# A graph network's node parts: finished in pieces beside the visits instead of in stops between them, with scaling in one operation per three tiles

**Profiler page.** How to read it: one execution, slowest core, us unless ns; L and a number is a source line. 1 busy time by engine, 2 the same in 40 slices (tenths; PEclk the granted TensorE clock), 3 DMA queues, 4 the chain that set the end, 5 groups by cost and what they waited for, 6 DMA issues and landing times.

```text
span 4133.6 us, 69534 instructions
## 1 busy us (share of the span) xinstructions
PE 2531.2 (61%) x13352; PEld 2004.4 (48%) x13353; DVE 2371.8 (57%) x7510; ACT 1448.9 (35%) x2878; POOL 2979.2 (72%) x3145
## 2 busy tenths in 40 slices
PE   4766666667666666666666666666665444444444
PEld 3555554555455555555555445454544343443434
DVE  6776656666676566566667577676764223332323
ACT  3554434444453444444445355454541000000000
POOL 5777777776577777777567777777745777777776
PEclk7998878787897887778888799898986555555556
DMA  4222222222122222222222232323221222221221
GB/s 104 58 58 63 57 63 58 61 58 56 46 58 58 62 58 63 58 62 58 47 55 58 64 83 57 89 58 84 57 61 50 53 53 56 53 57 52 56 53 49
DMA packets 124239, 248.26 MB, mean 60 GB/s; under 512 B 51726, under 2 KB 69883, under 8 KB 124100
## 3 DMA queue, kind: packets, MB, share of 16 engines
q0 software_dynamic: 100352, 221.38, 22.7%
q10 hardware_dynamic: 23052, 24.22, 1.8%
q1 hardware_dynamic: 696, 1.20, 0.1%
HBM read 226.47 MB, written 20.12 MB: 60 GB/s over the span
## 4 chain that ended last, share of the span: by engine, by line
POOL 57%; issue 23%; DMA 7%; PE 4%; DVE 4%; DVEq 3%; SPq 1%; ACT 1%; ACTq 1%; POOLq 0%
POOL ring L347 57%; DMA ring<-xtab,idx_gat 4%; DMA ring<-gtab,idx_rel 2%; SPq L312 1%; DVEq L949 1%; PE bank L586 1%; PE bank L627 1%; PE bank L615 1%; DMA gtab<-gmsg 1%; DVE acc L982 1%; PE bank L657 0%; DVE nmax_q L941 0%; ACT gmsg L471 0%; PE bank L538 0%; ACTq L259 0%
## 5 line engine op out<-in xcount | busy, mean ns | idle before, releaser
L347 POOL DMA_INDIRECT ring<-xtab,idx_gat x2352 | 2229.3, 948 | 819.8 <-issue 639.7
L347 POOL DMA_INDIRECT ring<-gtab,idx_rel x784 | 742.4, 947 | 314.8 <-issue 219.9
L586 PE MATMUL bank<-ring,pe_w 128*128 x5184 | 900.0, 327 | 89.6 <-ACT pe_w L427 44.4
L586 PEld LDWEIGHTS bank<-ring,pe_w 128*128 128x128 f32 x5184 | 771.2, 228 | 233.8 <-issue 231.0
L574 PE MATMUL bank<-ident,lmask 128*128 128x128 f32 x2592 | 482.8, 315 | 524.3 <-DVE lmask L924 521.8
L586 PE MATMUL bank<-ring,lmask 128*128 x1728 | 422.2, 424 | 543.3 <-DVE lmask L1106 543.2
L580 PE MATMUL bank<-ident,pt 128*128 128x128 f32 x2592 | 491.6, 320 | 334.3 <-ACT fade L422 187.4
L415 ACT ACTIVATE relu<-bank,ad_q 128x512 f32<-128x512 f32 x648 | 445.3, 687 | 701.7 <-PE bank L574 698.2
L586 PEld LDWEIGHTS bank<-ring,lmask 128*128 128x128 f32 x1728 | 366.1, 313 | 599.6 <-issue 598.2
L574 PEld LDWEIGHTS bank<-ident,lmask 128*128 128x128 f32 x2592 | 315.0, 156 | 681.2 <-DVE lmask L924 679.8
L427 ACT COPY pe_w<-bank 128x512 f32<-128x512 f32 x648 | 379.3, 585 | 707.7 <-PE bank L580 656.0
(11 more groups left out here) (168 smaller groups left out, 1057.0 us busy)
## 6 DMA issues: line engine op xcount, KB each, us to landing
ring<-xtab,idx_gat POOLq DMA_INDIRECT x2352
gtab<-gmsg ACTq DMA_DIRECT2D x25, 512.0 KB, 2.9
ring<-gtab,idx_rel POOLq DMA_INDIRECT x784
xtab<-stage ACTq DMA_DIRECT2D x6, 423.0 KB, 4.5
xtab<-stage ACTq DMA_DIRECT2D x6, 352.5 KB, 4.3
x_nm<-in_x_dram ACTq DMA_DIRECT2D x2, 768.0 KB, 6.0
out_dram<-x_nm ACTq DMA_DIRECT2D x2, 384.0 KB
out_dram<-x_nm ACTq DMA_DIRECT2D x2, 320.0 KB
```

Of the source, the lines that this page charges most:

```text
L347: pool.indirect_dma_start(ring[:, g % RING, j, 0:width], None, table, bass.IndirectOffsetOnAxis(idx[:, g, j:j + 1], 0)).then_inc(s_row[g % ...
L586: last = pe.matmul(bank[:, 0:width], lhsT=weights[:, b, j, :], rhs=ring_flat[:, bass.ds(slot * (J * RW) + j * RW, width)], start=(j == 0), ...
```

**Starting point.**

| what | value |
|---|---|
| median of 3 runs | 4137.46 us (4136.22 to 4138.06) |
| profiled execution, its own time | 4135.41 us |
| its span in the profile | 4133.6 us |
| busy: POOL / PE / DVE / ACT | 2979.2 / 2531.2 / 2371.8 / 1448.9 us |
| gathers on POOL, attention layers | 2352, mean 948 ns |
| gathers on POOL, relational layer | 784, mean 947 ns |
| idle time of POOL before one gather, inside a layer | 0.30 us |
| chain of work that ended last, by engine | POOL 57%, issue 23%, DMA 7% |

**Task.**

```python
def _gat_layer(h, src, dst, Ws, Wd, a_s, a_d, bias):
    xs = (h @ Ws).reshape(N, H, C);  xd = (h @ Wd).reshape(N, H, C)
    alpha_s = jnp.sum(xs * a_s, axis=-1);  alpha_d = jnp.sum(xd * a_d, axis=-1)
    e = leaky_relu(alpha_s[src] + alpha_d[dst], 0.2)
    ex = jnp.exp(e - segment_max(e, dst)[dst])
    alpha = ex / (segment_sum(ex, dst)[dst] + EPS)
    return segment_sum(xs[src] * alpha[:, :, None], dst).reshape(N, H * C) + bias
# three such layers, relu between them; then
x = layernorm(x + gat)
xw = jnp.einsum('ni,rio->rno', x, W)
msg = xw[rel, src] + bias_term[rel]
gate = sigmoid(sum(msg * gate_weight[rel], -1) + gate_bias[rel])
x = layernorm(x + relu(segment_sum(msg * gate[:, None], dst) + x @ loop_weight))
```

**Patch.** The parts 0 to 3 no longer stop the visits. The body behind each part's loop (in the third layer two bodies, and behind part 3 always two, the layer's last) is written out, and after each of its visits a `beside(k)` issues one piece of the finishing work on each engine. The last part is still finished in a stop at the layer's end. The scaling takes one multiplication per group of up to three tiles, by reciprocals spread over heads. The relation bias comes into the message banks by a matmul of a row of ones, ahead of the message matmul and into the same bank; ScalarE and VectorE scale by the gate straight from PSUM. At least three bodies lie between the ends of parts.

```diff
+LATE = PARTS - 1
-BODIES = (G * (N // W + 1) + Q - 1) // Q + 8
+BODIES = (G * (N // W + 1) + Q - 1) // Q + 16
+        def n_beside(l):
+            return 1 if l < L - 1 else 2
+        def plain_bodies(ends, n_early, l, m):
+            return ends[m - 1] + n_beside(l) if m else 1, ends[m] if m < LATE - 1 else n_early
...
 (TensorE)
+            def table_beside(l, m, k):
+                first, second = groups_of(m)
+                if k == 0 and m >= 1:
                     targets(l * PARTS + m, PART_TILES[m - 1], ps_part[1])
+                elif k == 1:
+                    turned(l, *first)
+                elif k == 3:
+                    turned(l, *second)
+                elif k == 4:
+                    part_rows(l, first[0])
+                elif k == 5:
+                    part_rows(l, second[0])
...
+            def messages(m, t):
+                for n, q in enumerate((1, 0)):
+                    if t > T_AT[m]:
+                        pe.wait_ge(s_gm, 2 * t + n - 1)
+                    elif q == 1:
+                        pe.wait_ge(s_gz, m + 1)
+                    half = slice(q * NREL // 2, (q + 1) * NREL // 2)
+                    pe.matmul(ps_part[q][:], lhsT=one_row[:], rhs=relb_bc[0:1, q * 512:(q + 1) * 512], start=True, stop=False)
+                    pe.matmul(ps_part[q][:], lhsT=h_fm[:, t * P:(t + 1) * P],
+                              rhs=wr_sb[:, half, :].rearrange("p r o -> p (r o)"), start=False, stop=True).then_inc(s_m, 1)
...
+            def relation_beside(m, s, k):
+                first, second = groups_of(m)
+                if s == 0 and k == 1:
+                    messages_taken(T_AT[m])
+                    node_group(*first)
+                elif s == 0 and k == 2:
+                    node_group(*second)
+                elif s == 0 and k == 6:
+                    x1_turned(*first)
+                    x1_turned(*second)
+                elif s == 1 and k == 0:
+                    gates(m)
+                elif s == 1 and 2 <= k < Q and k - 2 < PART_TILES[m]:
+                    messages(m, T_AT[m] + k - 2)
...
-                for m in range(PARTS):
-                    with pe.Fori(ends[m - 1] if m else 1, ends[m] if m < PARTS - 1 else n_bodies - 1) as i:
+                for m in range(LATE):
+                    with pe.Fori(*plain_bodies(ends, n_early, l, m)) as i:
                         visits(Q, base + i * Q, codes(pe, ENG.PE, i, -LAG_SUM, Q))
-                    if m < PARTS - 1:
-                        part(l, m)
+                    for s in range(2 if m == LATE - 1 else n_beside(l)):
+                        i = body_beside(ends, n_early, m, s)
...
+                        visits(Q, at, code[0:Q], more=more, beside=beside)
...
 (VectorE)
-                for n, t, k in groups_of(m):
-                    for i in range(t * H, (t + k) * H):
-                        last = dve.scalar_tensor_tensor(acc_w[:, i, 0:D], acc_w[:, i, 0:D], rden[:, i:i + 1], mask_lc,
-                                                        ALU.mult, ALU.mult)
-                    last.then_inc(s_done, 1)
+                dve.tensor_tensor(rden_h[:, 0:cols], rden[:, w].unsqueeze(2).to_broadcast([P, cols, H]),
+                                  head_m[:].unsqueeze(1).to_broadcast([P, cols, H]), ALU.mult)
+            def scaled(m, t, k):
+                w = slice(t * H, (t + k) * H)
+                sums = acc_w[:, w, 0:D].rearrange("p w (h c) -> p w h c", h=H)
+                dve.tensor_tensor(sums, sums, rden_h[:, w.start - W_AT[m]:w.stop - W_AT[m]].unsqueeze(3)
+                                  .to_broadcast([P, k * H, H, C]), ALU.mult).then_inc(s_done, 1)
...
-                    for q in range(2):
-                        dve.wait_ge(s_m, 2 * t + q + 1)
-                        dve.tensor_tensor(gmsg[:, b, q * 512:(q + 1) * 512], ps_part[q][:],
-                                          relb_bc[:, q * 512:(q + 1) * 512], ALU.add).then_inc(s_mu, 1)
...
 (ScalarE)
+            def relation_beside(m, s, k):
+                if s == 0 and k == 4:
+                    root(0, m)
+                elif s == 0 and k == 7:
+                    x1_out(m)
+                elif s == 1 and k == 1:
+                    gates(m)
+                elif s == 1 and 3 <= k < 7:
+                    messages(m, T_AT[m] + k - 3)
+                elif s == 1 and k == 7:
+                    for t in range(T_AT[m] + 4, T_AT[m + 1]):
+                        messages(m, t)
```

More of the change, by code:

```diff
@@ L284, in groups_of, with body_beside @@
             return [(2 * m + k,) + GROUPS[2 * m + k] for k in range(2)]
+        def n_beside(l):
+            return 1 if l < L - 1 else 2
+        def plain_bodies(ends, n_early, l, m):
+            return ends[m - 1] + n_beside(l) if m else 1, ends[m] if m < LATE - 1 else n_early
+        def body_beside(ends, n_early, m, s):
+            return (ends[m] if m < LATE - 1 else n_early) + s
         @block.sync
@@ L406, in _ @@
             act.activation(acc[:], ident[:, 0:1].to_broadcast([P, NW * AW]), ACT.Copy, scale=0.0).then_inc(s_zero, 1)
-            ends, n_bodies, n_visits, tail = counts(act)
+            ends, n_early, n_visits, early = counts(act)
             for s in (s_p, s_pc):
@@ L427, in weights, with visits @@
                 act.copy(pe_w[:, b].rearrange("p j m -> p (j m)"), ps_w[b][:]).then_inc(s_pc, 1)
-            def visits(n, first, code, back=True, more=True):
+            def visits(n, first, code, back=True, more=True, beside=None):
                 for k in range(n):
@@ L437, in visits @@
                     expo(t, k)
+                    if beside is not None:
+                        beside(k)
             def root(first, m):
@@ L451, in table_part @@
                 for n, _, _ in groups_of(m):
                     rows_out((l + 1) * 2 * PARTS + n, ps_part[n % 2], m)
+            def table_beside(l, m, k):
+                first, second = groups_of(m)
+                if k == 2:
+                    turned_out(l, *first)
+                elif k == 4:
+                    turned_out(l, *second)
+                elif k == 5:
+                    rows_out((l + 1) * 2 * PARTS + first[0], ps_part[0], m)
+                elif k == 6:
+                    rows_out((l + 1) * 2 * PARTS + second[0], ps_part[1], m)
@@ new lines, in x1_out, with gates @@
+            def x1_out(m):
+                for n, t, k in groups_of(m):
+                    act.wait_ge(s_x1, n + 1)
+                    act.copy(h_fm[:, t * P:(t + k) * P], ps_part[n % 2][:, 0:k * P]).then_inc(s_x1u, 1)
+            def gates(m):
+                act.wait_ge(s_gz, m + 1)
+                act.activation(ge[:, 0:PART_TILES[m], :], gz[:, 0:PART_TILES[m], :], ACT.Exp,
+                               scale=-1.0).then_inc(s_ge, 1)
+            def messages(m, t):
+                b, half = t % GBUF, NREL // 2
+                act.wait_ge(s_gate, m + 1)
+                if t >= GBUF:
+                    act.wait_ge(s_gt[b], 16 * (t // GBUF))
+                for n, q in enumerate((1, 0)):
+                    act.wait_ge(s_m, 2 * t + n + 1)
+                    if q == 0:
+                        act.wait_ge(s_gd, t + 1)
+                    for r in range(half * q if q else R_DVE, half * (q + 1)):
+                        last = act.activation(gmsg[:, b, r * D:(r + 1) * D], ps_part[q][:, (r - half * q) * D:(r - half * q + 1) * D],
+                                              ACT.Copy, scale=gate[:, t - T_AT[m], r:r + 1])
+                    last.then_inc(s_gm, 1)
+                act.wait_ge(s_gm, 2 * (t + 1))
+                act.dma_start(gtab[t * P * NREL:(t + 1) * P * NREL, :].rearrange("(p r) d -> p (r d)", r=NREL),
+                              gmsg[:, b, :]).then_inc(s_gt[b], 16)
@@ L459, in relation_part @@
                 act.activation(warm[:, 2 + 2 * m:3 + 2 * m], warm[:, 0:1], ACT.Exp)
-                for n, t, k in groups_of(m):
[L461 to L466, removed]
-                for t in range(T_AT[m], T_AT[m + 1]):
[L468 to L476, removed]
+                x1_out(m)
+                gates(m)
+                for t in range(T_AT[m], T_AT[m + 1]):
+                    messages(m, t)
[3 more added lines that the diff above has]
+                elif s == 0 and k == 7:
+                    x1_out(m)
+                elif s == 1 and k == 1:
[4 more added lines that the diff above has]
+                    for t in range(T_AT[m] + 4, T_AT[m + 1]):
+                        messages(m, t)
             for l in range(L):
-                part = table_part if l < L - 1 else lambda _, m: relation_part(m)
                 base = n_visits * l
@@ L484, in _ @@
                 visits(Q, base, code[1:], back=False)
-                for m in range(PARTS):
-                    with act.Fori(ends[m - 1] if m else 1, ends[m] if m < PARTS - 1 else n_bodies - 1) as i:
+                for m in range(LATE):
+                    with act.Fori(*plain_bodies(ends, n_early, l, m)) as i:
```

(213 more changed lines are left out.)

89 lines of the change are left out of this document (58 added, 31 removed).

**Effect.** The kernel now needs 0.61% more time.

| | before | after |
|---|---|---|
| median (range) | 4136.84 us (4135.02 to 4138.06, 4 runs) | 4160.34 us (4157.94 to 4165.45, 4 runs) |
| ratio of the runs | | 1.0061, 95% interval 1.005 to 1.0073 |
| profiled execution, its own time / span | 4135.41 / 4133.6 us | 4160.06 / 4158.1 us |
| busy POOL / PE / DVE / ACT | 2979.2 / 2531.2 / 2371.8 / 1448.9 us | 2985.0 / 2618.1 / 2303.7 / 1436.5 us |
| last gather of the third layer ends, to last visit's sums end | 44.8 us | 67.3 us |

What follows compares the result with a forecast made beforehand. The prediction took GpSimd's gathers to bound the kernel, with savings only at layers' ends: 14 us (first two layers) + 12 (third) + 4.5 (merged scaling) = 30 us, so 4107 us, 8 times in 10 between 4088 and 4126.

Steps and rivals of the forecast that it cites:

- the third layer's term of the sum: Stop for the third layer's fourth part, spread over visits: 26 of 38 us still paid, 12 us saved.
- The gathers set the pace, and only the ends of the layers count.: Whole kernel: 3136 GpSimd gathers of about 1.25 us run back to back, waiting only at the layers' ends.
- the pieces of the first three parts move nothing: Finishing work of the first three parts, within the layers: moving it changes nothing that sets the end.
- Seven microseconds saved at the end of each attention layer and 1.5 by the merged scaling: First two layers' ends: 7 us saved each; merged scaling shortens each layer's last part by some 1.5 us, 4.5 in all.
- 9 of some 16 us of such a stop would still be paid: Fourth part's stop in each of the first two layers: 9 of 16 us remain, 7 saved each.
- A matmul of the messages costs 0.91 us, so five tiles take 18 us of TensorE instead of 9.: Third layer's fourth part: the bias row doubles the message matmuls, at 0.91 us each, from 9 to 18 us.
- In the last part bias matmuls and dropped VectorE additions cancel.: Last part, still a stop: added bias matmuls and dropped VectorE additions about cancel, so no term in the sum.
- The way to a slower end: Third layer's two bodies: waits in turn make visits 8 us, 128 us instead of 100.6; about 4155 us; slower 0.08.

**Why the prediction was wrong.**

**The main cause.** The changed kernel adds the relation bias by a matmul of a single row ahead of each message matmul. With these in its stream TensorE stays at or falls to 1.2 GHz while it is busy. With the same bias matmul run over 128 rows, 127 of them zeros, and nothing else changed, the kernel takes 4121.6 us instead of 4160.3; with 1/128 in all rows 4121.2. In the last part of the third layer (three tiles of nodes) the twelve matmuls take 11.9 us at a granted clock of 0.88 instead of 24.1 us at 0.50, and GpSimd's wait ahead of the relation layer is 69.3 us instead of 111.9. These 39 us are more than the 23.5 us that the change lost: without them it is 15 us faster than before. Not all of it is the clock: at the high clock, too, a message matmul started 1.05 us after a one-row matmul, and 0.86 us after one of 128 rows. The bias matmuls at 128 rows cost another 13 us: with none, and so without the relation bias, the kernel takes 4108.1 us.

**The step that failed** is the third layer's term of the sum, 12 us saved. It put the twenty matmuls of messages beside the visits, four for each of the fourth part's five tiles, at 18 us, and the bias matmuls of the last part at nothing, against VectorE additions that are dropped. Measured were 29.6 us beside the visits, and 24.1 instead of 8.1 us in the last part: GpSimd's wait ahead of the relation layer grew from 75.3 to 111.9 us. With 128 rows the twenty took 17.6 us, but the 12 us did not appear even then: GpSimd's wait ahead of the relation layer was 6.0 us shorter than in the kernel before, and its gathers took 6.3 us longer. With the third layer's parts and messages as in the kernel before, and the rest of the change kept, the kernel takes 4117.5 us, less than with any bias matmul.

Point by point:

- *The gathers set the pace, and only the ends of the layers count.* Right: of the 24.5 us between the spans, -18.2 and +36.6 us lie in GpSimd's waits at layers' ends, 5.8 us in longer gathers. The rest of that step, that the pieces of the first three parts move nothing, holds for this kernel; with one-row bias matmuls in stops it does not: GpSimd then waited 62.5 us for ring slots inside the third layer.
- *Seven microseconds saved at the end of each attention layer and 1.5 by the merged scaling.* Right in size: the waits for the tables fell by 18.2 us, two of them from about 37.5 to 28.3 and 28.8 us, where 17 was forecast. With the third layer's parts and messages as before, the kernel took 4117.5 us, 18.9 less than before. The shares of the two were not taken apart, and that 9 of some 16 us of such a stop would still be paid was a guess with no row behind it: that the sum fits is partly luck.
- *A matmul of the messages costs 0.91 us, so five tiles take 18 us of TensorE instead of 9.* Wrong twice. The row of 3.63 us for four records was two matmuls, so that one was 1.8 us there and five tiles took 13.2 us before. And the clock was not in the sum: beside the visits the twenty matmuls took 29.6 us, in a stretch with a granted clock of 0.70; in a stop, with one-row bias, they take 40 us at 0.50. That the 18 us are near the 17.6 us measured with 128 rows is chance: 0.91 was half a matmul, at a granted clock of 0.50.
- *In the last part bias matmuls and dropped VectorE additions cancel.* Wrong: its matmuls took 24.1 us instead of 8.1, and the way from the last visit to the first relational gather grew from 30.5 to 44.6 us. With 128 rows it is 32.3 us, near the forecast, and the matmuls take 11.9 us.
- *The third layer saves 12 us.* This is the step that turned the sign: the wait there grew by 36.6 us. The visits ended 67.3 us after the last gather instead of 44.8; with 128 rows they end 37.0 us after it. Yet the move itself was not the loss: with 128 rows the kernel takes 4121.2 us beside the visits and 4124.0 us in stops. The ranges of the two overlap, since the 10.7 us shorter wait goes with 6.5 us of longer gathers; that the move saves anything is not shown.
- *The way to a slower end: each visit waits in turn for VectorE, ScalarE and four matmuls, 8 us a visit, 4155 us.* The time was near by luck, the cause is another. The two bodies took about 109 us (3003.33 to 3112.19), not 128, and the last part, which this way to a slower end left out, added 14 us. With 128 rows each visit with messages still waits 1.14 us for ScalarE and takes 7.35 us, and the kernel is faster than before. In the changed kernel such a visit took 7.9 us at the high clock, and 10.5 to 12 us where the clock fell.

Of the clock gate, the Trainium skill's page "TensorE: Matmul & The Clock Gate" says in the section "Part 1: The HAM clock gate" that "the default state is throttled, and activity releases the throttle". The trace does not bear this out if activity is read as busy time: TensorE was busy for 39.91 us of 40 with the clock at 0.50 throughout, in the kernel with stops and one-row bias. The measurement decides here.

**What to carry to other kernels.**

A row of ones times a bias is not a cheap way to add it: here the matmul took as long as a full one, and in long stretches TensorE stayed at half its clock, for the other matmuls around it too. VectorE's addition was the cheapest of the ways tried (4117.5 us). If a bias must come by matmul, run it over all 128 rows, with zeros if need be (4121.6 instead of 4160.3 us here), and look at the granted clock of that stretch, not only at the busy share. And before a row's mean is used as a price, see how many records one instruction leaves.

**What the runs showed of the hardware.**

- Alternating with matmuls of 128 rows, matmuls of one row kept the granted clock at 0.50 in stretches of 40 and 24.4 us in which TensorE was busy for 39.91 and 24.11 us. With 128 rows in both, the clock rose to 1.00 while the last part's messages ran, and the stretch had 0.88. Whether the other 127 rows held zeros or 1/128 made no difference (4121.6 and 4121.2 us). Both the matmul and its weight load run over these rows; which of the two matters was not tried.
- At the high clock, too, a one-row matmul of 512 columns was no shorter: in the changed kernel the two started 1.05 us apart (3055.83, 3056.88), two of 128 rows 0.86 us apart (3060.78, 3061.64).
- With the third layer's pieces beside the visits GpSimd was busy for 2985.0 to 2986.5 us in four kernels, against 2978.4 to 2980.0 us in stops and in the kernel before. In the trace of the changed kernel one gather near the layer's end took 2.27 us where 0.94 is usual. Why was not tried.
